# Applying the second layer norm of a turn on ScalarE instead of VectorE

**Profile.** The page is one execution under the profiler, slowest core; times in us unless marked ns, Lnnn a source line. Parts: engine busy times, 40 slices in busy tenths (PEclk is TensorE's granted clock), DMA queues, the critical chain, the costliest instruction groups (busy, mean ns, idle before and its releaser), DMA issues.

```text
span 357.1 us, 8118 instructions
## 1 busy us (share of the span) xinstructions
PE 313.1 (88%) x2239; PEld 270.8 (76%) x2239; DVE 250.8 (70%) x828; ACT 242.3 (68%) x552; POOL 163.7 (46%) x208
## 2 busy tenths in 40 slices
PE   7878999898998998979989898995899999999900
PEld 7347596694885957948759898985899999999900
DVE  2558989899899978797798755378633453433395
ACT  5796896987977879879577666773465565665500
POOL 5000000632704507237054058748888886576750
PEclk9889999999999999999999999999999999999965
DMA  6794000100100101001001322322533433231678
GB/s 170 187 414 177 0 2 1 32 31 3 53 7 19 47 0 37 25 7 54 2 24 37 91 65 82 84 49 66 148 107 84 105 85 82 70 82 36 233 235 271
DMA packets 26475, 29.49 MB, mean 83 GB/s; under 512 B 4101, under 2 KB 21040, under 8 KB 26176
## 3 DMA queue, kind: packets, MB, share of 16 engines
q1 hardware_dynamic: 22112, 20.51, 19.1%
q0 software_dynamic: 4320, 8.47, 7.3%
HBM read 17.20 MB, written 12.22 MB: 82 GB/s over the span
## 4 chain that ended last, share of the span: by engine, by line
PE 53%; DVE 26%; issue 8%; ACT 4%; DMA 2%; POOL 2%; DVEq 1%; POOLq 0%; ACTq 0%; SPq 0%
PE ps L1409 14%; PE ps L1265 6%; PE ps L1323 4%; PE ps L1395 3%; PE ps L1397 3%; PE ps L1396 3%; PE ps L1299 2%; PE ps L1238 2%; DVE O L914 2%; PE ps L1314 2%; DVE Ms L909 2%; PE ps L1381 2%; PE ps L1273 2%; DVE PT L879 2%; DVE Cum L812 2%
## 5 line engine op out<-in xcount | busy, mean ns | idle before, releaser
L465 POOL DMA_INDIRECT expert_rows<-HR,SlotI x64 | 69.9, 1092 | 21.6 <-issue 21.3
L453 POOL TENSOR_TENSOR PadP<-IdRw 128x1 f32<-128x1 f32 x48 | 13.7, 284 | 127.9 <-DVE HR L961 119.5
L1409 PE MATMUL ps<-W,G 128*128 x568 | 69.8, 275 | 0.0
L1409 PEld LDWEIGHTS ps<-W,G 128*128 128x128 f32 x568 | 66.8, 192 | 0.0
L476 POOL DMA_INDIRECT expert_out<-YS,Ids x55 | 57.9, 1052 | 17.1 <-issue 16.6
L1395 PE MATMUL ps<-XThi,W1b 128*128 128x256 f32 x124 | 37.6, 303 | 7.8 <-DVE XTlo L1122 5.5
L677 ACT ACTIVATE G<-ps 128x512 f32<-128x512 f32 x62 | 36.8, 599 | 10.8 <-PE ps L1397 6.9
L1299 PEld LDWEIGHTS ps<-VG,PT 128*128 128x128 f32 x256 | 32.1, 192 | 6.6 <-issue 3.3
L699 ACT ACTIVATE YS<-ps,Ids 128x128 f32<-128x128 f32 x55 | 17.7, 366 | 27.4 <-PE ps L1409 27.4
L1238 PE MATMUL ps<-Wvg,HT 128*128 128x512 f32 x64 | 34.6, 624 | 0.5 <-issue 0.5
L1397 PE MATMUL ps<-XThi,W1b 128*128 128x256 f32 x124 | 34.9, 282 | 0.0
(11 more groups left out here) (223 smaller groups left out, 672.9 us busy)
## 6 DMA issues: line engine op xcount, KB each, us to landing
Y<-expert_out SPq DMA_DIRECT2D x8, 512.0 KB, 5.4
XR<-expert_rows SPq DMA_DIRECT2D x31, 130.0 KB, 2.2
W<-in_w1T SPq DMA_DIRECT2D x1, 2048.0 KB, 10.5
W<-in_w2T SPq DMA_DIRECT2D x1, 2048.0 KB, 14.8
out<-X SPq DMA_DIRECT2D x8, 256.0 KB, 5.3
expert_rows<-PadRow SPq DMA_DIRECT2D x9, 130.0 KB
Gate<-gate_rows SPq DMA_DIRECT2D x1, 1024.0 KB, 4.9
expert_rows<-HR,SlotI POOLq DMA_INDIRECT x64, 2.5
```

What stands on the lines that cost most here:

```text
L465: nc.gpsimd.indirect_dma_start(rows_dram, bass.IndirectOffsetOnAxis(ap=SlotI[u][:, k, c:c + 1], axis=0), HR[u][:, k, c, :], None, bounds_c ...
L1409: ins = mm(bank_y(j, r)[:, half * D:(half + 1) * D], G[r % 2][:, k, t], w2, start=(k == 0), stop=(k == KH - 1))
```

**Timings so far.**

| | before |
|---|---|
| median of 3 runs | 357.86 us |
| the profiled execution, its own time | 358.87 us |
| its span in the profile | 357.1 us |
| TensorE busy (matmul) | 313.1 us, 88% |
| VectorE busy | 250.8 us, 70% |
| ScalarE busy | 242.3 us, 68% |
| share of the chain that ended last: PE, DVE, issue, ACT | 53%, 26%, 8%, 4% |

**Reference program.**

```python
def _layernorm(x, axis=-1, eps=1e-05):
    m = jnp.mean(x, axis=axis, keepdims=True)
    v = jnp.var(x, axis=axis, keepdims=True)
    return (x - m) / jnp.sqrt(v + eps)
...
    h = _layernorm(x, axis=-1) * (1 + ca) + sa
    x = x + ga * _L0_attn_ref(h, ...)
    h = _layernorm(x, axis=-1) * (1 + cb) + sb
    x = x + gb * _L0_ffn_ref(h, ...)
```

**Patch.**

`Nmr` gets a second half. VectorE's `n2` becomes `nb2`, one operation of 4 elements a partition (minus mean times reciprocal root), at the same place in its list. ScalarE gets `n2`, four activations with scale and bias that write `H2`, behind `r2` and `r1` and ahead of `ab` in a turn; in the drain it stands directly behind `r2`. In VectorE's drain list the piece for batch 7 moves ahead of block step 3. A batch now raises `xhat2` by one instead of by four.

```diff
-        Nmr = sa("Nmr", [P, C])
+        Nmr = sa("Nmr", [P, 2, C])
...
+            def n2(b, u):
+                wait(act, "nmr2", b + 1)
+                wait(act, "xT2", b)
+                for c in range(C):
+                    ins = nc.scalar.activation(H2[:, c, :], X[:, b, c, :], ACT.Identity, scale=Rstd[:, 1, c:c + 1], bias=Nmr[:, 1, c:c + 1])
+                ins.then_inc(s["xhat2"], 1)
...
                 "ek:0 rm:-1 vg1:0 eq:0 sg0:0 ot0:-1 ot1:-1 kev:0 qb:0 sg1:0 vg2:0 sg2:0 sg3:0 ht:1 r2:-1 r1:2 "
-                "ab:1 rl:1 ex:1 ln:1 h2t:-1 vg3:0 be0:-1 be1:-1 sq0:0 n1:2 sq1:0 vg0:1 fx:1 sex:-1"),
+                "n2:-1 ab:1 rl:1 ex:1 ln:1 h2t:-1 vg3:0 be0:-1 be1:-1 sq0:0 n1:2 sq1:0 vg0:1 fx:1 sex:-1"),
...
-                "... sg3:7 r2:6 weights0 h2t:6 "
+                "... sg3:7 r2:6 n2:6 weights0 h2t:6 "
-                "... 2 r2:7 3 4 "
+                "... 2 r2:7 n2:7 3 4 "
...
-            def n2(b, u):
+            def nb2(b, u):
                 wait(dve, "rstd2", b + 1)
-                wait(dve, "xT2", b)
-                for c in range(C):
-                    v.tensor_scalar(H2[:, c, :], X[:, b, c, :], MV[:, 1, c, 0:1], Rstd[:, 1, c:c + 1],
-                                    ALU.subtract, ALU.mult).then_inc(s["xhat2"], 1)
+                wait(dve, "xhat2", b)
+                v.scalar_tensor_tensor(Nmr[:, 1, :], MV[:, 1, :, 0], -1.0, Rstd[:, 1, :], ALU.mult, ALU.mult).then_inc(s["nmr2"], 1)
...
-                "... mk1:0 n2:-1 stb:0 ..."
+                "... mk1:0 nb2:-1 stb:0 ..."
-                "... 2 x2:7 st2:7 3 n2:7 4 5 ..."
+                "... 2 x2:7 st2:7 nb2:7 3 4 5 ..."
...
-                wait(pe, "xhat2", C * b + C)
+                wait(pe, "xhat2", b + 1)
```

More of the change, by code:

```diff
@@ L242, in build_program @@
                  "expk expq fx q_ps k_ps vg_ps vg sg khat koff ke qe qblk qs ket_ps ket ds_ps dt_ps s_st s_tmp "
-                 "sc_ps pt o_ps sq o_sb ms lnms rms onrm oT_ps oT wo_b at_ps x2 bn2 mv2 lnv2 rstd2 xhat2 xT2 h2T "
+                 "sc_ps pt o_ps sq o_sb ms lnms rms onrm oT_ps oT wo_b at_ps x2 bn2 mv2 lnv2 rstd2 nmr2 xhat2 xT2 h2T "
                  "lg_ps row_h row_id top at sel2 sel carry count pos_ps slot place2 slotu sh ex sum w01 scat0 scat1 held "
@@ L536, in n1 @@
                 for c in range(C):
-                    ins = nc.scalar.activation(Xh[:, c, :], X[:, b, c, :], ACT.Identity, scale=Rstd[:, 0, c:c + 1], bias=Nmr[:, c:c + 1])
+                    ins = nc.scalar.activation(Xh[:, c, :], X[:, b, c, :], ACT.Identity, scale=Rstd[:, 0, c:c + 1], bias=Nmr[:, 0, c:c + 1])
                 ins.then_inc(s["xhat1"], 1)
@@ L721, in _ @@
                 "ek:0 rm:-1 vg1:0 eq:0 sg0:0 ot0:-1 ot1:-1 kev:0 qb:0 sg1:0 vg2:0 sg2:0 sg3:0 ht:1 r2:-1 r1:2 "
-                "ab:1 rl:1 ex:1 ln:1 h2t:-1 vg3:0 be0:-1 be1:-1 sq0:0 n1:2 sq1:0 vg0:1 fx:1 sex:-1"),
+                "n2:-1 ab:1 rl:1 ex:1 ln:1 h2t:-1 vg3:0 be0:-1 be1:-1 sq0:0 n1:2 sq1:0 vg0:1 fx:1 sex:-1"),
                      B - 1, (
-                "ek:7 rm:6 vg1:7 eq:7 sg0:7 ot0:6 ot1:6 kev:7 qb:7 sg1:7 vg2:7 sg2:7 sg3:7 r2:6 weights0 h2t:6 "
-                "vg3:7 weights1 be0:6 be1:6 sq0:7 sq1:7 fill_a sex:6 rm:7 fill_b 0 1 ot0:7 ot1:7 2 r2:7 3 4 "
+                "ek:7 rm:6 vg1:7 eq:7 sg0:7 ot0:6 ot1:6 kev:7 qb:7 sg1:7 vg2:7 sg2:7 sg3:7 r2:6 n2:6 weights0 h2t:6 "
+                "vg3:7 weights1 be0:6 be1:6 sq0:7 sq1:7 fill_a sex:6 rm:7 fill_b 0 1 ot0:7 ot1:7 2 r2:7 n2:7 3 4 "
                 "h2t:7 5 be0:7 be1:7 sex:7 6-15"), early,
-                     r1=r1, n1=n1, ht=ht, rl=rl, ab=ab, ex=ex, ln=ln, ek=ek, eq=eq, fx=fx, qb=qb, kev=kev,
+                     r1=r1, n1=n1, n2=n2, ht=ht, rl=rl, ab=ab, ex=ex, ln=ln, ek=ek, eq=eq, fx=fx, qb=qb, kev=kev,
                      vg0=part(vg, 0), vg1=part(vg, 1), vg2=part(vg, 2), vg3=part(vg, 3),
@@ L789, in nb @@
                 wait(dve, "xhat1", b)
-                v.scalar_tensor_tensor(Nmr[:], MV[:, 0, :, 0], -1.0, Rstd[:, 0, :], ALU.mult, ALU.mult).then_inc(s["nmr"], 1)
+                v.scalar_tensor_tensor(Nmr[:, 0, :], MV[:, 0, :, 0], -1.0, Rstd[:, 0, :], ALU.mult, ALU.mult).then_inc(s["nmr"], 1)
                 if b == 0:
@@ L1142, in _ @@
             pipeline(dve, (
-                "qe:0 qs:0 st1:2 kt:0 x2:-1 st2:-1 mk0:0 sta:0 mk1:0 n2:-1 stb:0 wob:0 mk2:0 nb:2 scan:1 fd:1 "
+                "qe:0 qs:0 st1:2 kt:0 x2:-1 st2:-1 mk0:0 sta:0 mk1:0 nb2:-1 stb:0 wob:0 mk2:0 nb:2 scan:1 fd:1 "
                 "mk3:0 gt0:0 ra:-1 dif:1 rs:-1 gt1:0 ms:0 rd:-1 rc:-1 khat:1 on:0 ke:1"),
                      B - 1, (
-                "qe:7 qs:7 kt:7 table x2:6 st2:6 mk0:7 sta:7 mk1:7 n2:6 stb:7 wob:7 mk2:7 table1 mk3:7 gt0:7 "
-                "ra:6 rs:6 gt1:7 ms:7 fill rd:6 0 on:7 rc:6 1 took 2 x2:7 st2:7 3 n2:7 4 5 ra:7 rs:7 6 rc:7 rd:7 "
+                "qe:7 qs:7 kt:7 table x2:6 st2:6 mk0:7 sta:7 mk1:7 nb2:6 stb:7 wob:7 mk2:7 table1 mk3:7 gt0:7 "
+                "ra:6 rs:6 gt1:7 ms:7 fill rd:6 0 on:7 rc:6 1 took 2 x2:7 st2:7 nb2:7 3 4 5 ra:7 rs:7 6 rc:7 rd:7 "
                 "7 table2 8 table3 9 table4 10-15"), early,
@@ L1150, in _ @@
                      mk0=part(mk, 0), mk1=part(mk, 1), mk2=part(mk, 2), mk3=part(mk, 3), sta=sta, stb=stb,
-                     gt0=part(gt, 0), gt1=part(gt, 1), ms=ms, on=on, wob=wob, x2=x2, st2=st2, n2=n2,
+                     gt0=part(gt, 0), gt1=part(gt, 1), ms=ms, on=on, wob=wob, x2=x2, st2=st2, nb2=nb2,
                      ra=ra, rs=rs, rc=rc, rd=rd)
```

**Predicted.** TensorE, ScalarE and VectorE hand over closely in a turn, with ScalarE, not VectorE, expected to set it. Turns 6.3 us plus drain 0.7 and 1.8 us make about 8.8 us, some lost in slack: 365.5 us, between 361.5 and 368.5.

**Outcome.** Slower: a run takes 3.1% more time than it did.

The changed kernel took 369.62 us (median of 4 runs, 367.82 to 371.05) against 358.09 us before: a ratio of 1.0314, 95% interval 1.0246 to 1.0382. It is 11.5 us slower, in the direction forecast and 1.1 us above the range.

A forecast was written before the change was run, and what follows sets the result against it.

The forecast's parts named there:

- ScalarE is pushed back by 1.65 us and the turn grows by what exceeds the slack: Middle turns: four ScalarE operations delay H2T and the router matmul; about +0.9 us a turn, +1.2 us with weight split.
- Six turns give 6.3 us: Turns: three with the expert-weight split on VectorE and three others, 3.6 + 2.7 = 6.3 us.
- Batch 6's norm in the drain costs 0.7 us: Drain: batch 6's second norm on ScalarE delays H2T by some 0.7 us.
- Batch 7's norm ahead of the Gelu table load costs 1.8 us: Drain: batch 7's norm and its wait for VectorE precede the table load on the critical chain, about +1.8 us.
- Some of the sum is lost in later slack: Whole kernel: of the delays' sum, about 8.8 us, some is likely lost in later slack, so 365.5 us.
- The way to the other side, VectorE sets the turn and 351 us come out: Turns: 1.10 us freed on VectorE starts scan, masks and gating earlier; seven turns give about 351 us; chance of faster 0.04.

**Why the prediction was right in its mechanism and short in its sum.**

The main cause is that the norm's 1.65 us moved onto ScalarE at a place where ScalarE had less slack than that, and out of VectorE at a place where VectorE stood idle anyway. The six turns grew from 141.40 to 146.96 us, and with batch 7's norm alone put back on VectorE the kernel still took 364.08 us against 358.44 us before. The second cause is the drain of batch 7: a longer wait of TensorE, and half the clock behind it. With the clock held at 2.4 GHz behind that wait, by 12 identity matmuls that only fill the gap, the kernel took 365.94 us against 358.38 us before, 7.6 us more, which is the increase that was forecast.

- **ScalarE is pushed back by 1.65 us and the turn grows by what exceeds the slack.** Right. Forecast were +0.9 us for a plain turn and +1.2 us for one with the weight split; measured from update to update of X were 24.29 us instead of 23.46 us (+0.83) and 24.61 us instead of 23.46 us (+1.15). With only two of the four chunks on ScalarE, which keeps the hand-over and halves the time, the six turns grew by 1.42 us instead of 5.56 us in all, about 0.4 us in a turn with the split and 0.07 us in a plain one: it is the time beyond the slack that is paid, not the extra trip between engines.
- **Six turns give 6.3 us.** Nearly: 5.56 us. The first counted turn gave only 0.79 us and the last 0.82 us.
- **Batch 6's norm in the drain costs 0.7 us.** Right: 0.73 us.
- **Batch 7's norm ahead of the Gelu table load costs 1.8 us.** This is the step that failed. The wait itself was right (TensorE idle for 3.16 us instead of 1.29 us, +1.87 us), but the term stopped there. In the trace TensorE's granted clock fell from 2.4 to 1.2 GHz inside that gap, and the matmuls behind it took 6.10 us instead of 3.29 us. The clock had been put at nothing in the sum. The whole term measured +4.29 us to the end of the span (+3.65 us in a second trace). With 12 identity matmuls put into the gap the clock stayed at 2.4 GHz, the block took 3.29 us, the term shrank to +1.43 us, and 2.2 to 2.9 us of the span came back (365.94 us against 367.71 us timed). The Trainium skill, "TensorE: Matmul & The Clock Gate", section "HAM oscillation — how this bites in real kernels", tells of waits that leave TensorE idle and make the next matmuls start cold. Both traces of the changed kernel agree, with 0.50 granted behind 3.16 us of idleness; with batch 7's norm alone on ScalarE a gap of 3.24 us at the same place kept 1.00.
- **Some of the sum is lost in later slack.** The 1.2 us by which 8.8 us was cut came out, but partly by luck. Without the fall of the clock the terms measured 5.56, 0.73 and 1.43 us, together 7.7 us. Of the difference, 0.7 us is that the turns grew less than forecast; only some 0.4 us is delay of batch 7 that was taken up later (with the fall it was 4.67 us behind block 4 and 4.29 us at the end).
- **The way to the other side, VectorE sets the turn and 351 us come out.** It did not happen (seven times 1.10 us would have given 350 us). VectorE's busy time did fall by 7.1 us, but the scan now waited 1.23 us a turn for ScalarE's Ln, and the chain that ended last has 14% of ScalarE where it had 4%.

The Trainium skill, "ScalarE: Activation LUTs", section "Rules for kernel authors", sends plain adds and multiplies to VectorE rather than ScalarE. The trace agrees on the direction: 1.10 us for the four chunks on VectorE, 1.65 us on ScalarE. What set the price here was which of the two stood idle, since the 1.10 us taken from VectorE returned nothing.

What stays open: why a gap of the same kind (3.24 us) kept the clock at 2.4 GHz when only batch 7's norm was on ScalarE, at 360.63 us. What TensorE did just ahead of the gap does not tell the two apart: in the 17.6 us before it, matmuls kept it busy for 17.33 us in both traces. Nothing read from the traces here tells ahead of time that the clock falls at this place. Open as well is part of the size: the changed kernel was 11.5 us slower in the first set of runs and 9.3 us (367.71 us) when it was timed again, which is inside the range forecast.

**What to carry to other kernels.**

Before moving work between engines, find the wait that ends last behind each of the two places: time taken from an engine that idles there returns nothing, and time given to an engine costs what exceeds its slack, in every turn. Here the slack was 0.8 us between ScalarE's copy of the normed tokens (H2T) and the router matmul, and 0.4 us between its Ln and VectorE's scan. Where the move lengthens a gap on TensorE, price the gap and the block behind it at half the clock as well, as a second case. Discount a sum of delays for later slack only where a row shows that slack.

**What the runs showed of the hardware.**

The clock does not follow the length of one gap alone. Gaps of TensorE of 2.83 us before the change and of 3.24 us with batch 7's norm alone on ScalarE kept 2.4 GHz. One of 3.16 us in the changed kernel lost it, and so did one of 2.82 us some 20 us later in the kernel with the 3.16 us gap filled. What a fall costs depends on who sets the pace behind it. Where it fell behind the later gap, in which TensorE waits for a table that VectorE computes, it cost almost nothing: six microseconds at 1.2 GHz with batch 7's norm alone on ScalarE (1.84 us in all against 1.95 us of added wait), and about 3.4 us with two chunks on each engine and the drain as before (139.98 us from batch 7's update of X to the end against 140.01 us). Ahead of TensorE's own work, 20 us earlier, it cost 2.2 to 2.9 us.
